# Places of rotations, copies and relus along a dequantization pipeline, x turned by VectorE, and a low-rank product in four column groups

**Profile.** One profiled execution on the slowest core, in us unless ns is written; L12 is line 12 of the kernel. 1 busy time (PEld: TensorE's weight loads), 2 busy tenths in 40 slices (PEclk: granted clock), 3 DMA queues, 4 the chain that ended last, 5 costly groups with the idle time before them and its releaser, 6 DMA issues. The chain is left out here.

```text
span 444.9 us, 4313 instructions; the slowest of 8 cores (432.2 to 444.9 us)
## 1 busy us (share of the span) xinstructions
PE 366.5 (82%) x1222; PEld 203.8 (46%) x1222; DVE 298.2 (67%) x350; ACT 323.9 (73%) x360; POOL 261.1 (59%) x152
## 2 busy tenths in 40 slices
PE   3999499979979788899778725494999999789993
PEld 1447144768778525455454212141444444444640
DVE  0256899998256469769959688398778878771004
ACT  2438779776489779779999865699899999890000
POOL 2154669666467826555756844389777888773000
PEclk9999699989999955859969966598899999799998
DMA  8999998699999479956353913616775430558501
GB/s 200 294 329 305 328 238 199 148 274 326 319 308 319 134 229 304 306 193 196 141 157 66 389 50 81 219 51 214 232 259 180 128 116 38 159 185 254 219 0 47
DMA packets 28599, 90.50 MB, mean 203 GB/s; under 512 B 4160, under 2 KB 5568, under 8 KB 28512
## 3 DMA queue, kind: packets, MB, share of 16 engines
q1 hardware_dynamic: 28576, 90.23, 65.3%
HBM read 76.58 MB, written 11.01 MB: 197 GB/s over the span
## 5 line engine op out<-in xcount | busy, mean ns | idle before, releaser
L270 POOL TENSOR_TENSOR ring<-ring,scale_rows 128x1024 f32<-128x1024 f32 x66 | 170.4, 2582 | 102.5 <-DVE ring L250 101.2
L250 DVE TENSOR_TENSOR ring<-term_b,sum 128x1024 f32<-128x1024 f32 x66 | 80.7, 1222 | 44.3 <-ACT term_b L191 36.2
L1001 PE MATMUL gu<-ring,x2T 128*128 128x512 f32 (+1 forms) x192 | 86.3, 607 | 16.7 <-ACT x2T L1098 6.1
L191 ACT ACTIVATE bent<-code,slope_bias 128x1024 f32<-128x1024 int32 x66 | 75.4, 1143 | 29.6 <-DMA code<-in_codes 29.5
L241 DVE SCALAR_TENSOR_TENSOR sum<-term_a,sum 128x1024 f32<-128x1024 f32 x66 | 80.3, 1217 | 18.7 <-ACT term_a L191 18.1
L258 POOL TENSOR_SCALAR sum<-code 128x1024 f32<-128x1024 int32 x66 | 75.2, 1139 | 23.1 <-DMA code<-in_codes 18.0
L227 DVE TENSOR_SCALAR clamp_a<-code 128x1024 f32<-128x1024 int32 x66 | 71.3, 1080 | 25.0 <-DMA code<-in_codes 25.0
L191 ACT ACTIVATE term_a<-bent,slope_bias 128x1024 f32<-128x1024 f32 x66 | 73.2, 1108 | 14.5 <-DVE sum L241 14.5
L191 ACT ACTIVATE term_b<-clamp_a,slope_bias 128x1024 f32<-128x1024 f32 x66 | 73.0, 1106 | 4.6 <-DVE ring L250 4.6
L191 ACT ACTIVATE bent<-bent,slope_bias 128x1024 f32<-128x1024 f32 x66 | 75.3, 1140 | 0.0
L429 PE MATMUL qkv_acc<-x_all,w_qkv_slots 128*128 128x512 f32 x128 | 59.6, 627 | 14.2 <-DMA x_all<-in_xT 7.9
(11 more groups left out here) (113 smaller groups left out, 299.2 us busy)
## 6 DMA issues: line engine op xcount, KB each, us to landing
code<-in_codes SPq DMA_DIRECT2D x66, 512.0 KB, 7.0
w_qkv_slots<-in_w_qkv SPq DMA_DIRECT2D x24, 512.0 KB, 12.9
spill<-ring SPq DMA_DIRECT2D x20, 512.0 KB, 12.1
late<-spill SPq DMA_DIRECT2D x20, 512.0 KB, 5.0
ctx_raw<-in_ctx SPq DMA_DIRECT2D x8, 512.0 KB, 6.4
wo_slots<-in_w_o SPq DMA_DIRECT2D x6, 512.0 KB, 8.4
scale_rows<-in_scales SPq DMA_DIRECT2D x10, 256.0 KB, 4.1
x_all<-in_xT SPq DMA_DIRECT2D x4, 512.0 KB, 11.0
```

Source lines behind the costliest of these rows:

```text
L191: self.nc.scalar.activation(out, src, ACT.Prelu, bias=self.bias[:, j:j + 1], scale=scale, alpha=alpha).then_inc(done, 1)
L250: self.nc.vector.tensor_tensor(self.ring[:, slot_of(p)], self.term_b[:], total, ALU.add).then_inc(self.b_added, 1)
L270: self.nc.gpsimd.tensor_tensor(slot, slot, rows, ALU.mult).then_inc(self.weight_ready, 1)
L1001: last = nc.tensor.matmul(to, x2T[:, kt], tile[:, k * wide:(k + 1) * wide], start=kt == 0 and not begun, stop=begun and kt == KT - 1)
```

**Timings so far.**

| what (slowest core) | value |
|---|---|
| time of the profiled execution | 446.83 us |
| its span | 444.9 us |
| ScalarE busy | 323.9 us (73%) |
| TensorE busy | 366.5 us (82%) |
| VectorE busy | 298.2 us (67%) |
| GpSimd busy | 261.1 us (59%) |
| ScalarE's first Prelu of a tile, one | 1143 ns, x66 |
| its idle time for codes, in all | 29.5 us |
| 0 to 20 us: DMA engines' busy share, rate | 0.90, 232 GB/s |
| 20 to 60 us | 0.98, 310 GB/s |
| 60 to 100 us | 0.85, 217 GB/s |
| 100 to 125 us | 1.03, 316 GB/s |

**Reference program.**

```python
x = layernorm(x + attn(x))        # 16 heads of 64, rotary q and k, causal, then Wo
x = layernorm(x + fake_quant(x) @ fake_quant(ctx))     # ctx 1024 x 1024
W = lambda codes, absmax: (NF4[codes].reshape(o, i // 64, 64) * absmax[:, :, None]).reshape(o, i).T
y1 = x @ Wg + x @ g_lora_a @ g_lora_b        # 1024 -> 2752, rank 16
y2 = x @ Wu + x @ u_lora_a @ u_lora_b
x3 = relu(y1) * y2
x  = layernorm(x + x3 @ Wd + x3 @ d_lora_a @ d_lora_b)     # 2752 -> 1024
```

**Change tried.** Five edits. (1) `RUNS` is lower for nine of its ten passes, and the places at which a rotated pass is gathered follow it. (2) In the first loads, the codes of tile 2 go ahead of projection weights 2, the rotary table ahead of weights 3, and the codes of tile 3 (`feed(0)`) and the own x ahead of weights 4. (3) The turned x is copied by VectorE where ScalarE did it; of VectorE's two steps that stood ahead, one (stage 79) now stands behind the copies, and the first gate product waits for each half of x by itself. (4) The places of relus, products and copies of h in the last phase are others. (5) The 22 matmuls of the down low-rank product write four column groups of 32, and the second factor is loaded four times, one below the other, so that its product sums the groups.

```diff
-RUNS = [4, 10, 14, 20, 26, 30, 36, 42, 47, 48]
+RUNS = [2, 5, 8, 14, 19, 22, 28, 34, 41, 48]
             deq.load_scales(sp, 0)
+            deq.load_codes(sp, 2)
             load_w(2)
-            deq.load_codes(sp, 2)
+            sp.dma_start(cs_k[:], rope_k).then_inc(cs_k_landed, 16)
+            deq.feed(sp, 0)
             load_w(3)
-            sp.dma_start(cs_k[:], rope_k).then_inc(cs_k_landed, 16)
             sp.dma_start(x_own[:], xqT).then_inc(own_landed, 16)
+            load_w(4)
             sp.dma_start(cs_q[:], rope_q).then_inc(cs_q_landed, 16)
-            for i in range(4, SLOTS):
-                load_w(i)
+            load_w(5)
...
-            due += [(RUNS[n] + 2.5, gather, n) for n in range(ROTATED)]
+            due += [(RUNS[n] + 1.5, gather, n) for n in range(ROTATED)]
...
-            for stage in range(WO_END + 2, EARLY * STAGES):
-                deq.step(dve, stage)
+            deq.step(dve, WO_END + 2)
...
-        db = sb("d_lora_b", [RP, D])
+        db = sb("d_lora_b", [P, D])
-        tdT = sb("d_lora_t", [RP, T])
+        tdT = sb("d_lora_t", [P, T])
...
-        gate_ready = [12, 16, 23, 31, 39, 46]
-        ready = [13, 19, 27, 35, 43, 50]
-        turned = [17, 24, 32, 40, 47, 52]
+        gate_ready = [10, 16, 23, 29, 37, 46]
+        ready = [11, 20, 27, 34, 42, 49]
+        turned = [17, 24, 30, 38, 47, 52]
...
+                    if c == 0 and m == 0:
+                        pe.wait_ge(x_copied, kt // (KT // 2) + 1)
                     last = nc.tensor.matmul(to, x2T[:, kt], tile[:, k * wide:(k + 1) * wide],
...
-            pe.wait_ge(x_copied, 2)
             gate_up(0, 0)
...
             for f in range(FT):
-                last = nc.tensor.matmul(td_ps, da[:, f], hT[:, f], start=f == 0, stop=f == FT - 1)
+                last = nc.tensor.matmul(td_ps[f % 4 * RP:(f % 4 + 1) * RP], da[:, f], hT[:, f], start=f < 4, stop=f >= FT - 4)
...
-            for stage in range(first, first + 3):
-                deq.term(act, stage)
-            act.wait_ge(x_turned, 1)
-            for i in range(2):
-                nc.scalar.activation(x2T[:, 4 * i:4 * i + 4], x_ps[:, i], ACT.Copy, scale=UNIT).then_inc(x_copied, 1)
-            for stage in range(first + 3, first + 7):
+            for stage in range(first, first + 7):
                 deq.term(act, stage)
...
-            for stage in range(first, end):
+            dve.wait_ge(x_turned, 1)
+            for i in range(2):
+                nc.vector.tensor_scalar(x2T[:, 4 * i:4 * i + 4], x_ps[:, i], UNIT, None, ALU.mult).then_inc(x_copied, 1)
+            for stage in range(first - 1, end):
                 deq.step(dve, stage)
```

More of the change, by code:

```diff
@@ L366, in _ @@
             deq.load_scales(sp, 0)
+            deq.load_codes(sp, 2)
             load_w(2)
-            deq.load_codes(sp, 2)
+            sp.dma_start(cs_k[:], rope_k).then_inc(cs_k_landed, 16)
+            deq.feed(sp, 0)
             load_w(3)
-            sp.dma_start(cs_k[:], rope_k).then_inc(cs_k_landed, 16)
             sp.dma_start(x_own[:], xqT).then_inc(own_landed, 16)
+            load_w(4)
             sp.dma_start(cs_q[:], rope_q).then_inc(cs_q_landed, 16)
-            for i in range(4, SLOTS):
-                load_w(i)
+            load_w(5)
             due = [(freed(i), load_w, i) for i in range(SLOTS, len(UNITS))]
-            due += [(p * STAGES, lambda p: deq.feed(sp, p), p) for p in range(A_TILES)]
-            due += [(RUNS[n] + 2.5, gather, n) for n in range(ROTATED)]
+            due += [(p * STAGES, lambda p: deq.feed(sp, p), p) for p in range(1, A_TILES)]
+            due += [(RUNS[n] + 1.5, gather, n) for n in range(ROTATED)]
             for _, issue, n in sorted(due, key=lambda d: d[0]):
@@ L932, in ffn_phase @@
         y_ps = [y_first[:], gu[:, 1]]
-        t_ps, td_ps = y_first[0:2 * RP, 0:T], gu[0:RP, 0, 0:T]
+        t_ps, td_ps = y_first[0:2 * RP, 0:T], gu[:, 0, 0:T]
         gu_bank = lambda c, m: gu[:, m if c < NC - 1 else 0, 0:CHUNKS[c]]
@@ L959, in _ @@
                     sp.dma_start(da[:], d_lora_a).then_inc(da_landed, 16)
-                    sp.dma_start(db[:], d_lora_b).then_inc(db_landed, 16)
+                    for i in range(P // RP):
+                        sp.dma_start(db[i * RP:(i + 1) * RP], d_lora_b).then_inc(db_landed, 16)
                 if 0 <= p - EARLY - 6 < LATE:
@@ L1074, in _ @@
             pe.wait_ge(td_copied, 1)
-            pe.wait_ge(db_landed, 16)
+            pe.wait_ge(db_landed, 16 * P // RP)
             for i in range(2):
```

**Predicted.** TensorE and tiles together were taken to end the projection phase, ScalarE's tiles to pace the last: 7 + 5 + 3.4 = 15.4 us off 446.8, about 431.5; slower runs lift the median to 432.5, range 424 to 442.

**Effect.** Faster: a run takes 3.0% less time than it did.

The changed kernel takes 435.88 us (median of 4 runs, 435.10 to 436.37), the kernel before 450.62 us (median of 4, 446.79 to 475.86; a fourth run, 447.90, has come to the three of the first section). The ratio is 0.970, 95% interval 0.960 to 0.980: faster. The profiled executions took 435.43 and 446.83 us. In some executions one die or both run at a lower clock and take longer; where most executions of an experiment were such, its time isn't compared with anything and its trace is read on the other cores.

What follows compares the result with a forecast made beforehand.

Steps and rivals of the forecast that it cites:

- the projection phase would give 7 us, half of TensorE's waits: Projection phase: TensorE and tiles end together; half of TensorE's 13.3 us of waits goes, 7 us, with 0 to 11 possible.
- the busy DMA engines that the forecast named: Projection phase: tiles lose time to late codes, and from 20 to 60 us the DMA engines are busy 98%.
- it could fail by rotations placed too early: Projection phase: VectorE stands for unfinished passes, 10 us more there, 5 gained later, about 452 us; slower by over 2%: 0.04.
- the start of the last phase would give 5 us: Last phase: VectorE's copies of the turned x move TensorE and the first ring slot up about 5 us; ScalarE then sets pace.
- the earlier relu saves TensorE time but is no gain: Last phase: the earlier relu saves some of TensorE's 5.57 us wait, but no gain, as TensorE then waits for tiles.
- four column groups run side by side and save 3.4 us: Behind the last tile: the 4.92 us down low-rank product takes a quarter and a little, 3.4 us less; otherwise nothing.

**Why the time came out near the prediction, and which steps of it missed.**

The time fell by 11.4 us in the profiled executions and by 3% in the ratio (0.970, 0.960 to 0.980). In those two executions the main cause is the last phase: 12.2 of the 13.1 us by which the mean core became shorter lie there. 5.3 us are the start behind the turned x, 3.3 the places of relus and products, 3.6 the low-rank product. A total of 15.4 us had been forecast, from 7 in the projection phase, 5 at the start and 3.4 for the low-rank product. That the sum came near is in part luck: the 6.4 us that the projection phase fell short were half made up by 3.3 us from places that had been put at nothing.

*That the projection phase would give 7 us, half of TensorE's waits.* This is the term that was mis-sized. TensorE's 13 us of waits did go, and it was done 10 us earlier (141 against 151 us, mean of the cores), but the attention phase began 0.6 us earlier: TensorE now stands 5 to 16 us at the barrier. The tiles, paced by ScalarE's dequantization, end the phase, and ScalarE's waits for codes in it are as long after as before (30.9 and 31.0 us). The forecast read that TensorE and the tiles end together, at about 152 us; but on the slowest core GpSimd's product behind the last sum ended at 155.47 us, 1.9 us behind the last copy of v and 0.35 ahead of the attention phase, and on the mean of the cores ScalarE had stood only 1.4 us for TensorE's v passes in the whole phase, so TensorE's 13 us could be worth little. Why the codes are late is open. Part of it is the queue: a gather of a rotated pass is eight issues in 5.2 us ahead of the next codes, and with two transfers a gather and the same bytes ScalarE's waits for codes fell from 21.3 to 17.4 us (mean of the cores); at the low clock of that run TensorE's passes set the end of the phase, so a gain from it wasn't shown. The rest may be the busy DMA engines that the forecast named. Halving a wait for them is no calculation: the question is which engine reaches the barrier last, and for that its own waits had to be summed. (To put the list of the first loads right: the codes of tile 3 went ahead of weights 3, and the own x stood ahead of weights 4 before the change as well; what went behind weights 4 is the rotary table of q.)

*That it could fail by rotations placed too early.* At a granted clock of 0.85 they do lie too early: VectorE stood 4.5 us for passes that hadn't ended (mean of the cores; nothing with the old front end, that is the old places of rotations and the old order of the first loads), held ScalarE up, and the attention phase began 1.6 to 2 us later than with the old front end on the same chip. The kernels with the early rotations stayed 0.6 to 1.5% below the kernel before all the same, by their last phase.

*That the start of the last phase would give 5 us.* Right: 8.09 to 2.84 us from the turn to the first gate product, and the pace of ScalarE carried it to the last gate tile. With the copies given back to ScalarE the stretch from the turn to that tile was 4 us longer, and with the copies on VectorE alone 5.5 us shorter (115.5 against 121.0 us, at nearly the same clock).

*That the earlier relu saves TensorE time but is no gain.* This step failed. With the old places alone put back the stretch from the turn to the last gate tile took 115.0 us against 111.5 to 112.0, at the high clock (on three chips). TensorE's idle time was indeed no gain by itself; but the places also decide when ScalarE stands for TensorE at the next relu, and when VectorE's product delays the sum that ScalarE's next Prelu needs. With the old places its waits for TensorE at the relus and for VectorE's sum were 2.1 and 4.6 us in that stretch, with the new ones 0.7 and 3.0 (mean of the cores): the 3.0 us between them are the whole gain. ScalarE is the engine that sets the pace there, so that each counts. On a chip that granted 0.85 the same places gave nothing (117.7 us with them, 116.9 without): they saved 1.5 us of waits for VectorE and cost 2.2 of waits for TensorE, whose gate and up products take longer at that clock.

*That four column groups run side by side and save 3.4 us.* Right: the 22 products (44 matmuls in the trace) took 1.50 us where they took 4.99, and the tail from the last gate tile is 3.6 us shorter on the mean, 3.7 where nothing else delays it. The Trainium skill, in "TensorE: Matmul & The Clock Gate", Part 3 on packing small matmuls, says that outputs at different groups of 32 PSUM partitions run concurrently, and gives a factor of 2.38 for three of them with 512 moving columns; the trace agrees, with a factor of 3.3 for four with 128 columns.

*What the forecast had no term for:* the clock. On two further chips the kernel before was granted 0.85 of the clock on the mean and the kernels with the new front end 0.89 to 0.91, in turn on the same chip. On one of them the new front end alone was worth 1.6% (447.7 against 454.6 us), with the attention phase at 152.7 us where it began at 161.3 and 161.6 with the old one, and the whole change 5% (432.96 us, ratio 0.950). In the projection phase TensorE ran there at 0.81 to 0.82 with the old front end and ended its passes at 160 us, and mostly at 1.00 with the new one, ending at 137. On yet another chip all kernels had 0.85, with either front end. How much of the first measurement's 14.7 us between the medians is of this kind can't be told, as only one execution of the kernel before has its clock on record there. Its two lowest times, 446.79 and 447.90 us, are 11 to 12 us above the changed kernel.

**What to carry to other kernels.**

Ahead of a barrier, removing an engine's waits is worth what the engine that arrives last gains by it: here TensorE came 10 us earlier and the phase ended 0.6 us earlier. Where one engine sets the pace, price a change by that engine's waits: a copy moved to an engine that is free at that moment gave 5.3 us, and moving small operations by one or two stages, so that the pacing engine waits less for its neighbours, gave 3 us more. Places tuned to the ends of passes hold for one clock; at a lower one they gave nothing. Where two kernels are compared, look at the clock that each was granted: here the same change was worth 3% in one measurement and 5% in another. And accumulate thin outputs in column groups: it cost one multiplication over more rows and took 70% off the product.

**What the runs showed of the hardware that was not expected.**

Two kernels can be granted different clocks in the same stretch while TensorE works without a break in both. From 60 to 130 us it was 1.00 (the level of 2.4 GHz) with the new front end and 0.82 with the old one, on the same chip, with 70.00 of 70.00 us busy in both (core 3), and 326 against 251 matmuls done. Ahead of that stretch TensorE had worked without a break from 8.8 us on with the new front end, and had stood still for 6.47 us up to 51.0 us with the old one; but core 0 of the old front end got 0.81 with no break after 8.8 us. On another chip it was 0.81 to 0.85 with either front end. In one execution of the changed kernel with the old places of the last phase, cores 2 and 3 ran this stretch at 0.81, and cores 0 and 1 of the same die at 1.00 and 0.98. What tips it wasn't tested. The Trainium skill, in "TensorE: Matmul & The Clock Gate", Part 1, tells of a peak-current limiter that takes a whole die to 13/16 of the full clock once three of its cores run dense matmuls; the 0.81 to 0.82 seen here is that level. But with the new front end alone dense matmuls on all eight cores ran at 0.95 to 1.00, and two cores of a die were at the lower level without the other two, which the rule as told would not have; the measurement decides.

Eight small transfers out of one queue took 4.8 to 6.6 us to issue, and two of four times the size 1.1 to 1.7 us (all gathers of the projection phase, all cores). A load behind them is issued later by that; of the 24 us or so that this took out of the queue in the phase, ScalarE's waits for codes gave back 3.9 (mean of the cores, at a clock of 0.85).
